# Probabilities of two dense attention layers turned by VectorE in squares and moved by DMA, in place of TensorE transposes

## The diff under test

In the two dense layers the TensorE transposes, the `high` and `low` copies and the two-part value products are gone. VectorE transposes each tile of probabilities inside its 32x32 squares, into a ring. For each group of four tiles, 16 DMAs of 128 KB then put the squares into the places that a full transpose gives them, SBUF to SBUF; SyncE issues the half with b = 0, 1 and ScalarE the half with b = 2, 3, and neither issues before the whole move of the group before has landed. TensorE multiplies values and turned probabilities in plain f32, 512 queries at once: blocks of keys alternate between the two 64-column halves of the array, and the two halves of the result are added as before. The values are kept as one f32 copy in these layers. The value products come seven steps behind the scores (four before); the freed PSUM banks hold a third tile of scores; the ring of query parts has two places in all layers (three before); output projections begin earlier, with all three parts; and the low parts of the outputs are kept beside the outputs.

```diff
@@ -48,17 +48,26 @@
 PARTS = (4, 4, 2)
 SETS = tuple(TILES[kind] // PARTS[kind] for kind in range(3))
 
-BANKS = (1, 2, 2)
+BANKS = (1, 0, 2)
 TURN = (4, 2, 2)
-VALUE = (8, 4, 4)
-
-SCORES = (4, 2, 1)
+VALUE = (8, 7, 4)
+
+SCORES = (4, 3, 1)
 PROBS = (8, 3, 3)
 PROB_COLS = (3 * P, TOK, TOK)
-SPLITS = (8, 4, 4)
-SPLIT_COLS = (4 * P, TOK, TOK)
+SPLITS = (8, 0, 4)
+SPLIT_COLS = (4 * P, 0, TOK)
+
+RING = 3
...
+SQUARES = P // SQUARE
+MOVES = SQUARES * SQUARES
+GROUP = 4
+GROUPS_OF = TILES[1] // GROUP
+SET_RING = 2
 
 OUT_TILES = (4, 4, 2)
+VALUE_STEP = (2, GROUP, 2)
 
...
@@ -226,16 +239,23 @@
         xl = sb("xl", [P, CH, TOK], F32R)
 
 
+        with ExitStack() as same:
+            x_low = same.enter_context(nc.sbuf_tensor("x_low", [P, PAIRS, 2, TOK], F32R))
         x = sb("x", [P, PAIRS, 2, TOK])
-        sa = sb("sa", [P, 3, HALF], F32R)
-        sl = sb("sl", [P, 3, HALF], F32R)
+        sa = sb("sa", [P, SET_RING, HALF], F32R)
+        with ExitStack() as same:
+            indT = same.enter_context(nc.sbuf_tensor("indT", [GROUPS, C], F32))
+        sl = sb("sl", [P, SET_RING, HALF], F32R)
         ma = sb("ma", [P, 3, TOK], F32R)
         ml = sb("ml", [P, 3, TOK], F32R)
-        vop = sb("vop", [P, 2, QT, 2, 2, D], F32R)
+        vals = sb("vals", [P, 2, QT, 2, D])
         vt = sb("vt", [P, TOK])
         probs = sb("probs", [P, 3, TOK])
-        high = sb("high", [P, 4, TOK], F32R)
-        low = sb("low", [P, 4, TOK], F32R)
+        with ExitStack() as same:
+            high = same.enter_context(nc.sbuf_tensor("high", [P, GROUP, TOK], F32R))
+            low = same.enter_context(nc.sbuf_tensor("low", [P, GROUP, TOK], F32R))
+            vop = same.enter_context(nc.sbuf_tensor("vop", [P, 2, QT, 2, 2, D], F32R))
+        ring = sb("ring", [P, RING, GROUP * TOK])
         wraw = sb("wraw", [P, 2, CH, P])
         whigh = sb("whigh", [P, 2, CH, P], F32R)
         wlow = sb("wlow", [P, 2, CH, P], F32R)
...
@@ -306,11 +325,21 @@
             if kind == 0:
                 return scb[:, g % 4, 0:P * len(key_tiles(0, t))]
             at = 2 * (g % SCORES[kind])
+            if at == 4:
+                return ptb[:].rearrange("p a b -> p (a b)")
             return scb[:, at:at + 2, :].rearrange("p a b -> p (a b)")
 
         def value_bank(kind, i):
 
             return pjb if kind == 0 and i >= OUT_BANKS0 and i % 2 else pvb
+
+        def out_half(kind, i, half, wide):
+            cols = value_bank(kind, i)[half * D:(half + 1) * D, 0, 0:wide]
...
+
+        def out_place(kind, e, n, at, wide):
+            cols = x[e * D:(e + 1) * D, n, 0, at:at + wide]
+            return cols.rearrange("p (t a i) -> p a t i", t=GROUP, a=SQUARES) if kind == 1 else cols
 
         def prob_of(kind, g, t):
...
@@ -337,9 +366,31 @@
 
             return xh[:, CH // 2 + i, :] if i < CH // 2 else xl[:, i, :]
 
-        def out_low(j):
-
-            return (high[:, 0], high[:, 1], low[:, 0], low[:, 1], high[:, 2], high[:, 3])[j]
+        def out_low(i):
+
+            return x_low[:, i, 0, :]
+
+        def flip_slot(group):
+            return 2 * group % RING
+
+        def key_slot(group):
+            return (2 * group + 1) % RING
+
+        def flipped_tile(g):
+            spread = ring[:, flip_slot(g // GROUP), :].rearrange("p (b t i) -> p b t i", t=GROUP, i=SQUARE)
+            return spread[:, :, g % GROUP, :]
+
+        def move_from(group, a, b):
+            blocks_of = ring[a * SQUARE:(a + 1) * SQUARE, flip_slot(group), :] \
+                .rearrange("p (k b c) -> p k b c", k=QT, b=SQUARES)
+            return blocks_of[:, :, b, :]
+
+        def move_to(group, a, b):
+            keys = ring[b * SQUARE:(b + 1) * SQUARE, key_slot(group), :].rearrange("p (k q) -> p k q", k=QT)
+            return keys[:, :, a * P:(a + 1) * P]
+
+        def moved_all(u, group):
+            return f"moved{group % 2}", u.at(f"moved{group % 2}", 16 * MOVES * (group // 2 + 1))
 
         units = [Unit(layer) for layer in range(LAYERS)]
...
+            def move(u, group):
+                sp.wait_ge(S["flipped"], u.at("flipped", GROUP * (group + 1)))
+                if group:
+                    name, count = moved_all(u, group - 1)
+                    sp.wait_ge(S[name], count)
+                for b in range(SQUARES // 2):
+                    for a in range(SQUARES):
+                        sp.dma_start(move_to(group, a, b), move_from(group, a, b)).then_inc(S[f"moved{group % 2}"], 16)
+
+            def dense_steps(u):
+                first = u.place("v", 2)
+                for s in range(u.tiles + 4):
+                    for i in range(first, u.place("o", 3) + 1):
+                        pair, half = divmod(i - first, 2)
+                        if s == 16 * (pair - 1) + (8, 16)[half] or s == 0 and pair == 0:
+                            weights(u, i)
+                    if s % GROUP == 1 and s > GROUP:
+                        move(u, s // GROUP - 1)
+
             for u in units:
                 for place, (what, n) in enumerate(blocks(u.layer)):
-                    if u.layer or place >= 2:
-                        name, count = u.freed(place - 2)
...
@@ -707,6 +798,20 @@
                             first = False
                     mm.then_inc(S["value_ps"], 1)
 
+                def group_values(group):
+                    head = group * GROUP // QT
+                    name, count = moved_all(u, group)
+                    pe.wait_ge(S[name], count)
+                    pe.wait_ge(S["o_dve"], u.at("o_dve", group))
+                    if group * GROUP % QT == 0 and head % 2 == 0:
+                        pe.wait_ge(S["v_done"], u.at("v_done", head + 2))
+                    for kt in range(QT):
+                        half = kt % 2
+                        keys = ring[:, key_slot(group), kt * HALF:(kt + 1) * HALF]
+                        mm = pe.matmul(pvb[half * D:(half + 1) * D, 0, :], vals[:, head // 2 % 2, kt, head % 2, :], keys,
+                                       start=(kt < 2), stop=(kt >= QT - 2))
+                    mm.then_inc(S["value_ps"], 1)
+
                 def product(c, h, j, parts=(0, 1, 2)):
 
...
@@ -849,7 +953,11 @@
                 def v_round(n, g, bank):
                     act.wait_ge(S["v_ps"], u.at("v_ps", n * 2 + g + 1))
                     if n >= 2 and g == 0:
-                        act.wait_ge(S["value_ps"], u.at("value_ps", (n - 1) * HT[kind]))
+                        act.wait_ge(S["value_ps"], u.at("value_ps", 2 * (n - 1) * HT[kind] // VALUE_STEP[kind]))
+                    if kind == 1:
+                        act.activation(vals[:, n % 2, 4 * g:4 * g + 4].rearrange("p t e d -> p (t e d)"), bank,
+                                       ACT.Copy).then_inc(S["v_done"], 1)
+                        return
                     act.activation(vop[:, n % 2, 4 * g:4 * g + 4, :, 0, :],
                                    bank.rearrange("p (t e d) -> p t e d", t=4, e=2),
                                    ACT.Copy).then_inc(S["v_high"], 1)
...
@@ -930,8 +1038,8 @@
                     n, e = divmod(head, 2)
                     at = i * OUT_TILES[kind] % HT[kind] * P
                     wide = OUT_TILES[kind] * P
-                    act.wait_ge(S["value_ps"], u.at("value_ps", (i + 1) * OUT_TILES[kind] // 2))
-                    act.activation(x[e * D:(e + 1) * D, n, 0, at:at + wide], value_bank(kind, i)[0:D, 0, 0:wide],
+                    act.wait_ge(S["value_ps"], u.at("value_ps", (i + 1) * OUT_TILES[kind] // VALUE_STEP[kind]))
+                    act.activation(out_place(kind, e, n, at, wide), out_half(kind, i, 0, wide),
                                    ACT.Copy).then_inc(S["o_act"], 1)
 
                 def fill(s):
...
@@ -966,11 +1074,24 @@
 
                 def exponential(g):
                     t = g % HT[kind]
-                    act.wait_ge(S["turned"], u.at("turned", (g - PROBS[kind] + 1) * BANKS[kind]))
+                    if kind != 1:
+                        act.wait_ge(S["turned"], u.at("turned", (g - PROBS[kind] + 1) * BANKS[kind]))
+                    elif g >= PROBS[kind]:
+                        act.wait_ge(S["flipped"], u.at("flipped", g - PROBS[kind] + 1))
                     act.wait_ge(S["max_done"], u.at("max_done", g + 1))
                     act.activation(prob_of(kind, g, t), score_of(kind, g, t), ACT.Exp,
                                    bias=negmax[:, g % COLS:g % COLS + 1],
                                    accum_out=rsum[:, g % COLS:g % COLS + 1]).then_inc(S["exp_done"], 1)
+
+                def move(group):
+                    act.wait_ge(S["flipped"], u.at("flipped", GROUP * (group + 1)))
+                    if group:
+                        name, count = moved_all(u, group - 1)
+                        act.wait_ge(S[name], count)
+                    for b in range(SQUARES // 2, SQUARES):
+                        for a in range(SQUARES):
```

(98 more changed lines are left out.)

33 lines of the change are left out of this document (19 added, 14 removed).

## What the kernel has to compute

```python
qkv = x.reshape(B, S, C) @ qkv_w.T + qkv_b          # S = 1024
q, k, v = split by heads                            # (heads, S, 64)
attn = jnp.einsum('bqc,bkc->bqk', q * scale, k)
attn = attn + rel_h[..., :, None] + rel_w[..., None, :]
attn = jax.nn.softmax(attn, axis=-1)
out = jnp.einsum('bqk,bkc->bqc', attn, v)
out = out.reshape(B, nh, h, w, hd).transpose(0, 2, 3, 1, 4).reshape(B, h, w, C)
return out @ proj_w.T + proj_b
```

## Baseline

| what | value |
|---|---|
| time, median of 3 runs | 1644.15 us (1641.74 to 1644.68) |
| span of the profiled execution (slowest core) | 1653.2 us (cores: 1646.6 to 1653.2) |
| TensorE busy | 1553.7 us, 94% |
| VectorE busy | 1030.0 us, 62% |
| ScalarE busy | 936.4 us, 57% |
| GpSimd busy | 561.5 us, 34% |
| chain that ended last, share of TensorE | 76% |
| DMA moved | 60.81 MB, mean 37 GB/s |

### One profiled run, no edit

One profiled execution on the slowest core, in us unless ns is written; L12 is line 12 of the kernel. 1 busy time (PEld: TensorE's weight loads), 2 busy tenths in 40 slices (PEclk: granted clock), 3 DMA queues, 4 the chain that ended last, 5 costly groups with the idle time before them and its releaser, 6 DMA issues.

```text
span 1653.2 us, 23778 instructions; the slowest of 8 cores (1646.6 to 1653.2 us)
## 1 busy us (share of the span) xinstructions
PE 1553.7 (94%) x8988; PEld 1319.5 (80%) x8988; DVE 1030.0 (62%) x1783; ACT 936.4 (57%) x1723; POOL 561.5 (34%) x506
## 2 busy tenths in 40 slices
PE   5999899999999999999999999999999999799997
PEld 4778887775888888888877878888888777688876
DVE  6237785624566676667755357777778865644553
ACT  2247783238666676667723467676777832355552
POOL 0246672120433343334311244343444411323220
PEclk9999999999999999999998999999999998889999
DMA  3500003220000000000032100000000021300002
GB/s 118 134 29 1 1 1 110 111 71 20 20 11 11 11 18 13 11 1 1 26 126 98 38 30 11 11 20 11 11 11 1 1 80 64 105 20 29 21 10 57
DMA packets 21072, 60.81 MB, mean 37 GB/s; under 512 B 3008, under 2 KB 4032, under 8 KB 20832
## 3 DMA queue, kind: packets, MB, share of 16 engines
q1 hardware_dynamic: 17808, 51.70, 10.5%
q10 hardware_dynamic: 3152, 7.61, 1.2%
HBM read 52.22 MB, written 7.08 MB: 36 GB/s over the span
## 4 chain that ended last, share of the span: by engine, by line
PE 76%; DVE 11%; ACT 7%; issue 4%; DMA 1%; POOL 1%; SPq 0%; ACTq 0%; DVEq 0%; POOLq 0%
PE pvb L704 12%; PE ptb L674 10%; PE pjb L439 5%; PE pjb L440 5%; PE pjb L441 5%; PE scb L439 4%; PE scb L441 4%; PE scb L440 4%; PE scb L654 3%; PE scb L656 3%; PE scb L655 3%; PE scb L715 3%; DVE negmax L1241 3%; PE scb L717 3%; PE scb L719 3%
## 5 line engine op out<-in xcount | busy, mean ns | idle before, releaser
L1393 POOL TENSOR_SCALAR probs<-probs,rinv 128x1024 f32<-128x1024 f32 (+2 forms) x312 | 295.9, 950 | 541.1 <-DVE rinv L1246 540.9
L1241 DVE TENSOR_REDUCE negmax<-scb 128x1 f32<-128x1024 f32 (+2 forms) x312 | 313.2, 1004 | 180.8 <-PE scb L656 132.9
L964 ACT ACTIVATE high<-ptb 128x512 fp32r<-128x512 f32 (+2 forms) x528 | 279.4, 572 | 199.0 <-PE ptb L674 197.0
L1254 DVE TENSOR_TENSOR low<-ptb,high 128x512 fp32r<-128x512 f32 (+2 forms) x528 | 326.2, 651 | 19.4 <-ACT high L964 17.1
L971 ACT ACTIVATE probs<-scb,negmax 128x1024 f32<-128x1024 f32 (+2 forms) x312 | 294.8, 945 | 52.6 <-DVE negmax L1241 51.3
L1350 POOL TENSOR_TENSOR wlow<-wraw,whigh 128x768 fp32r<-128x768 f32 x82 | 152.8, 1863 | 460.5 <-ACT whigh L808 460.4
L674 PE MATMUL ptb<-ident,probs 128*128 128x128 f32 x1992 | 274.3, 275 | 21.3 <-DVE low L1254 21.2
L674 PEld LDWEIGHTS ptb<-ident,probs 128*128 128x128 f32 x1992 | 233.2, 141 | 65.3 <-issue 32.2
L704 PE MATMUL pvb<-high,vop 128*128 128x256 f32 (+1 forms) x983 | 250.9, 293 | 6.6 <-DVE x L1265 3.2
L704 PE MATMUL pvb<-low,vop 128*128 128x256 f32 (+1 forms) x983 | 240.1, 282 | 0.0
L704 PEld LDWEIGHTS pvb<-high,vop 128*128 128x128 f32 x983 | 187.4, 191 | 9.4 <-issue 5.6
(11 more groups left out here) (166 smaller groups left out, 2566.3 us busy)
## 6 DMA issues: line engine op xcount, KB each, us to landing
wraw<-wq_in SPq DMA_DIRECT2D x24, 384.0 KB, 3.2
wraw<-wo_in SPq DMA_DIRECT2D x24, 384.0 KB, 3.8
wraw<-wk_in SPq DMA_DIRECT2D x20, 384.0 KB, 3.0
wraw<-wv_in SPq DMA_DIRECT2D x20, 384.0 KB, 3.1
x_mid<-x ACTq DMA_DIRECT2D x12, 512.0 KB, 5.6
probs<-x_mid SPq DMA_DIRECT2D x12, 512.0 KB, 5.3
x<-xT_in SPq DMA_DIRECT2D x6, 512.0 KB, 9.7
x<-mask_in SPq DMA_DIRECT2D x6, 512.0 KB, 5.9
```

The costliest lines, as they stand in the source:

```text
L964: act.activation(split_of(high, kind, g, cols), bank_of(kind, g, b, cols), ACT.Copy).then_inc(S["high_done"], 1)
L1241: dve.tensor_reduce(negmax[:, g % COLS:g % COLS + 1], score_of(kind, g, t), AX.X, ALU.max, negate=True).then_inc(S["max_done"], 1)
L1254: dve.tensor_tensor(split_of(low, kind, g, cols), bank_of(kind, g, b, cols), split_of(high, kind, g, cols).bitcast(F32), ALU.subtract) \
L1393: pool.tensor_scalar(prob, prob, rinv[:, g % COLS:g % COLS + 1], 1.0, ALU.mult, ALU.mult) \
```

## Expected

TensorE was taken to set the pace before, the move with its bubbles after, at 3.6 us per step. 96 x 0.75 + 96 x 0.45 = 115 us saved, some 3 us lost: 1525 us predicted, range 1440 to 1640.

## On the chip

Run time went up by 19.3%.

The changed kernel takes 1963.23 us (median of 4, 1962.15 to 1963.81) where the kernel before, beside it, took 1644.41: a ratio of 1.193, 95% interval 1.188 to 1.198, 319 us more. The forecast was 1525 us, between 1440 and 1640.

What follows compares the result with a forecast made beforehand.

Steps and rivals of the forecast that it cites:

- TensorE sets the pace before, 4.35 and 4.05 us per tile: Two dense layers before the change: TensorE busy 96 to 99%, 4.35 us per tile in the second, 4.05 in the third.
- plain f32 value products: TensorE, dense layers: 8 products of 512 columns per four tiles, 4,096 columns at 1 ns, 4 us, 1.0 us per tile.
- The square transposition at 1.2 us per tile: VectorE, dense layers: the added transposition estimated near the reduction, 1.2 us, giving VectorE 2.9 us per tile.
- The move at 13.5 us per group, from 45 ns per packet: Moving squares: 2 MB in 4,096 packets, 256 per engine at 45 ns, 11.5 us plus 2 us; 3.4 us per tile.
- The 2 us to start and land: Move of each group: 2 us to start and land, added to 11.5 us of packets.
- ScalarE loses 1.2 us and gains eight issues per four tiles.: ScalarE, dense layers: 1.2 us less work per tile, eight DMA issues more per four tiles.
- The clock: TensorE, dense layers: a 512-column pass counted at 0.22 us, its time at full clock.
- The strongest way to slower: Move: a packet takes 75 ns, a group 21 us, a step 5.3 us, kernel near 1850 us; slower given 0.18.
- a step of 3.6 us: Dense layers after the change: the move's 3.4 us per tile plus bubbles where both issuers wait for the last move.
- 115 us saved less 3 us of waiting: Both dense layers: 96 x 0.75 + 96 x 0.45 us saved, some 3 us lost waiting for each layer's last group.

## Afterwards

### Why the prediction was wrong

The main cause: ScalarE is held by issuing. Once per four tiles it issues eight of the DMAs that move the squares, in a row, at 1.13 us each, 8.6 us in which it makes no exponential and no copy out of PSUM. In the timeline of one such move the maxima, scores and scalings of the other engines end for want of them within 2.3 us, and TensorE then waits 7.7 us for a copy (start, us, engine and line, operands, and in brackets the idle time before with what ended it):

```profile
1190.10 8.59 ACTq L1093 DMA_DIRECT2D ring<-ring  x8
1198.74 0.59 ACT L1042 ACTIVATE x<-pvb 64x512 f32<-64x512 f32 x1 [8.52 <-issue]
1200.09 0.79 PE L528 MATMUL pjb<-xh,whigh 128*128 128x512 f32 x1 [7.72 <-ACT vt L950]
```

48 groups x 8.6 = 413 us held; the profile puts 403.8 us of idle time ahead of ScalarE's next activation down to issuing. With all 16 issues of a group given to SyncE, the bytes and DMAs the same, the kernel took 1690 us in place of the changed kernel's 1986 (1963 in the result); with all 16 given to ScalarE, 2067.

- **TensorE sets the pace before, 4.35 and 4.05 us per tile.** It does, and in the stretches that the forecast counted the pace was so. Over the whole layers, from the first exponential to the last, it is 4.14 and 3.85 us, so the saving was reckoned from too slow a pace. The terms also add up to 1644 - 115 + 3 = 1532 us, where 1525 was named. The new work was costed nearly rightly. A group's plain f32 value products were forecast at 4 us: at full clock they took 3.65 us, as in this row of the timeline of a run in which half the squares were left unmoved, where 16 records are 8 products:

```profile
1190.99 3.65 PE L819 MATMUL pvb<-ring,vals 128*64 128x512 f32 x16
```

  The Trainium skill's page "TensorEngine Tiling (Array Packing)", under "When to Use Tiling", gives twofold column tiling when the stationary operand has 64 columns. The trace agrees, as two weight loads come together every 0.43 us and the products behind them overlap: 16 records of 0.59 us each took 3.65 us. That the two are one for each half of the array's columns is my reading of it.
- **The square transposition at 1.2 us per tile.** It took 1.235 us.
- **The move at 13.5 us per group, from 45 ns per packet.** The packet was a little high and the landing too low. In the changed kernel the packets of ScalarE's queue take 12.6% of 16 x 1960.4 us; without the 317 us of its transfers before, 3,635 us for 104,448 packets, 35 ns each. The 2 us to start and land were an assumption; from issue to landing the move's DMAs took 4.0 to 4.3 us in the median. The two nearly cancel: with SyncE as the only issuer one move went from its first issue to the first of the next in 13.2 us, though not every one did (the last point below).
- **"ScalarE loses 1.2 us and gains eight issues per four tiles."** This is the step that failed. The issues were named and never given a time, so the sum took them as nothing. They are 8.6 us per group, 2.2 us per tile, and they come in one piece, longer than the work that lies ready for the others can bridge: in the move shown TensorE had 2.3 us of it. With ScalarE's eight issues made in portions of 3, 3 and 2 over three steps the kernel took 1716 us, though there each issue also took 0.63 us in place of 1.13. That the block itself costs is seen beside a run in which each DMA moved half as much: ScalarE was held 5.4 us per group in one block there, against 5.0 us in portions, and it took 1836 us. The trace of before had the question in it: its issues took 0.32 to 0.38 us each in the median, and eight of 0.33 us would have been 2.6 us per group. The squares' issues cost 0.6 us at the least.
- **What drew an issue out to 1.13 us.** One issuer alone paid 0.62 us (SyncE) or 0.64 us (ScalarE) for a whole DMA; two at once paid 1.13 us for whole ones and 0.60 and 0.63 us for halves. ScalarE's 384 DMAs of 256 runs are those 104,448 packets, 17 on each of 16 engines (the page counts 12,336 more packets under 512 bytes than before, near the 768 x 16 = 12,288 of one per DMA and engine), and 17 x 35 ns = 0.59 us, near the 0.54 us per DMA at which the two together got rid of 16 in 8.6 us. I read this as issuers held until there is room for what they issue; that is argued from these numbers, not shown apart. The DMA engines' busy share in those 8.6 us is 0.79. Whether the room that it waits for is in the engines' queues or in what writes them, no run here tells. The Trainium skill's "DMA: Bandwidth & Descriptors", under "Issuing engines are not separate DMA queues", says that concurrent issuers share the same 16 engines and save only the time it takes to initiate, "usually small relative to the DMA itself". Here the two issuers together took 8.6 us and one took 10.75 us for the same 16 DMAs, which agrees with the sharing. But the initiating was not small: 0.62 us on the one issuer, against 0.59 us of packets on each DMA engine, and 4.0 us from issue to landing.
- **The clock.** The forecast had TensorE at full clock throughout. After the two holds that I read it is lower: 0.67 in the 9.8 us after one and 0.62 in the 11.6 us after the other, with 128x512 products every 0.43 us in place of 0.23. Over the run the clock was 0.87 to 0.88 on every core, and 0.97 to 0.98 before. With SyncE issuing alone it was 0.92 to 0.94, with all 16 issues on ScalarE 0.84 to 0.85 (the changed kernel on that chip: 0.84 to 0.87). So it is lower the longer ScalarE is held, and I take it for a part of the same loss; that is argued, as no run holds the clock apart from the stops, and its share was not measured by itself.
- **The strongest way to slower** was named as a packet of 75 ns. A slower kernel was given 0.18, but by another mechanism: the packets took 35 ns.
- **What the sum would have been with ScalarE free.** I had forecast a step of 3.6 us, and 115 us saved less 3 us of waiting. With SyncE issuing all, a tile took 4.06 us over the second layer and 3.99 over the third, and the kernel 1.5% more than before (95% interval 0.0 to 3.0%). With half the squares left unmoved besides, it was 3.68 and 3.49 us, and 58 us less than before. So the forecast gain was too high even without the hold, for three reasons. TensorE waits 118 us in all for squares that have not landed. Against the 4.14 and 3.85 us of before, a step of 3.6 would have saved about 75 us and not 115. And outside the steps the kernel with SyncE issuing lost 30 us more than before, where 3 were allowed: its first exponential of the second layer begins 11 us later, and the pauses behind the two dense layers are 10 and 9 us longer. Why a group takes 16.7 us in the mean from 460 to 760 us, when one move followed another in 13.2, is left open.

### What to carry to other kernels

Give every DMA that an engine issues a time on that engine, from the issue's own row in the trace (its queue's line, not the busy time), times the number in one place of its program. An engine that does its instructions in the order of its program, in the middle of a softmax pipeline, should issue few DMAs at a time, or none: with eight issues in one block the kernel took 329 us more than the one before beside it, with the eight in three portions, each issue shorter too, 55 us more. And a busy share that falls on all engines at once is a sign to look at the queues' lines in the chain of work that ended last.

### What was not expected of the hardware

- An issue is not a fixed price. The weight loads' issue on SyncE is 0.33 us in the median and up to 1.33 us beside the moves in the changed kernel, where before the longest for the weight of this row was 0.42 us. It was not fixed before either: one load of another weight (wo) took 1.46 us to issue, outside the dense steps. The row of the changed kernel:

```profile
L429 SPq DMA_DIRECT2D wraw<-wv_in x20: 327/328/1329, 72.2 to 1834.0; - x20
```

- A square's DMA with 128 runs of 512 bytes costs 0.60 us to issue, a weight load with 128 rows of 3 KB 0.33 us. No run here varied the shape alone, so what makes the difference is open.
- SBUF to SBUF, the packets of the moves, 512 bytes but for one shorter in 17, took 35 ns each, and their 50.35 MB in 3,635 us are 13.9 GB/s per DMA engine. Before, 2.9 KB took 156 ns, 18.6 GB/s, mostly loads from HBM. A sixth of the length came with three quarters of the rate; the move was 178 GB/s while two engines issued.
